# A four-stage residual kernel in fp32: first copy, GpSimd low parts, bank reads and layer norm rows at the seam between blocks

## The diff under test

GpSimd's weight low parts are cut into pieces (up weights in four, down weights and the staged matrices in two), and its sums of the next block's first weights are made right behind the feed-forward, with those weights loaded earlier. The first copy of product 0 waits for the first of the four low parts in place of all four. The differences T1, T2 and T3 read z of the second half from its PSUM bank, adding the bias there, in place of ScalarE's copy in SBUF; the output rows' matmuls wait for these reads. At the seam the layer norm rows 0 and 1 come ahead of the last low parts, and each of the first four products waits for the row of its own bank. The gate's first terms move one quad later, and the matmul of the gate's weights two tiles earlier.

```diff
 # sync: loads(GATE_AT + 2) ahead of the wait for gate_term; then, if nxt,
+                    for s in range(2):
+                        sp.wait_ge(up_split, passes + PASSES - 1 + s)
+                        up_weight(s, bass.ds(expert1, 1), 0)
 ...
 def up_rest(s, blk, q):
-                pool.tensor_tensor(flat(w_lo[s])[:, 0:OPERANDS], raw[s][:, :, :].rearrange("p s n -> p (s n)"),
-                                   flat(w_hi[s])[:, 0:OPERANDS].bitcast(F32), ALU.subtract).then_inc(up_split, 1)
+                for at in (slice(0, 2), slice(2, 4), slice(4, 6), slice(6, 7)):
+                    cols = slice(at.start * PAIR, at.stop * PAIR)
+                    ins = pool.tensor_tensor(flat(w_lo[s])[:, cols], raw[s][:, at, :].rearrange("p s n -> p (s n)"),
+                                             flat(w_hi[s])[:, cols].bitcast(F32), ALU.subtract)
+                ins.then_inc(up_split, 1)
 ...
 # gpsimd, end of body
+                if nxt:
+                    combine(0, blk + 1, 0)
+                    combine(1, blk + 1, 0)
                 for i in range(TT):
                     inverse_std(blk * (HV * TT) + i, i)
                 if nxt:
-                    pool.wait_ge(temp_done, blk * (HV * KT) + HV * KT)
-                    combine(0, blk + 1, 0)
                     up_rest(0, blk + 1, 0)
-                    combine(1, blk + 1, 0)
 ...
 def up(s, blk, q, first=False):
+                def row_free(i):
+                    if not (isinstance(blk, int) and blk == 0):
+                        pe.wait_ge(scaled_ready, blk * (HV * TT) - TT + i)
                 if first:
                     pe.wait_ge(z_ready, blk * (HV * KT) + HV * KT)
-                    if not (isinstance(blk, int) and blk == 0):
-                        pe.wait_ge(scaled_ready, blk * (HV * TT))
+                    pe.wait_ge(t_sum_ready, blk * 8 + 2)
+                    row_free(1)
                 product(X0, s, A11, lambda k: zed(k, 0))
 ...                                   # row_free(2), (3), (4) ahead of the products in X1, X2, X3
 # tensor, gate's weights
-                down(blk, last, 1, 1, no_wait, start=False, tiles=((0, 2), (0, 3), (1, 0), (1, 1)))
+                down(blk, last, 1, 1, no_wait, start=False, tiles=((0, 2), (0, 3)))
                 pe.wait_ge(gate_norm, blk * 2 + 2)
 ...
 # tensor, out_rows(1)
+                            pe.wait_ge(t_sum_ready, blk * 8 + 8 + (2, 4, 7, 7)[i])
 # scalar, copy_first
-                            act.wait_ge(p_lo_ready, (blk * NQ + q) * 4)
+                            act.wait_ge(p_lo_ready, (blk * NQ + q) * 4 - 3)
 # vector, combos
-                    dve.tensor_tensor(t_sum(j, k), a, b, ALU.subtract).then_inc(t_sum_ready, 1)
+                    dve.scalar_tensor_tensor(t_sum(j, k), ps[:, Z_BANK + m, :], c_col[:, bass.ds(row, 1), m:m + 1].rearrange("p a k -> p (a k)"), other,
+                                             ALU.add, ALU.subtract).then_inc(t_sum_ready, 1)
 ...
+                low((T4, 0), (T2, 0), (T2, 1), (T3, 0), (T3, 1))
+                for i in range(2):
+                    norm(i)
+                low((T4, 1),)
+                norm(2)
+                z_low(2)
+                norm(3)
+                z_low(3)
 # vector, quad: gate_terms(0) right behind sums(0, q) of quad GATE_AT + 1, before at the end of quad GATE_AT
```

More of the change, by code:

```diff
@@ L367, in body @@
                 loads(GATE_AT + 1, shared, QF)
+                loads(GATE_AT + 2, shared, QF)
                 sp.wait_ge(gate_term, blk * 2 * KT + KT)
                 load_g0(1)
-                loads(GATE_AT + 2, shared, QF)
+                if nxt:
+                    row1, j1 = row_of(blk + 1)
+                    expert1 = load_id(2, row1, 4)
+                    for s in range(2):
+                        sp.wait_ge(up_split, passes + PASSES - 1 + s)
+                        up_weight(s, bass.ds(expert1, 1), 0)
                 sp.wait_ge(up_done, (passes + PASSES - 1) * PRODUCTS)
@@ L380, in body @@
                     expert1 = load_id(2, row1, 4)
-                    for s in range(2):
-                        sp.wait_ge(up_split, passes + PASSES - 1 + s)
-                        up_weight(s, bass.ds(expert1, 1), 0)
                     sp.wait_ge(down_split, blk * NQ + NQ)
@@ L452, in up_rest @@
                 pool.wait_ge(up_hi_ready, blk * PASSES + 2 * q + s + 1)
-                pool.tensor_tensor(flat(w_lo[s])[:, 0:OPERANDS], raw[s][:, :, :].rearrange("p s n -> p (s n)"),
-                                   flat(w_hi[s])[:, 0:OPERANDS].bitcast(F32), ALU.subtract).then_inc(up_split, 1)
+                for at in (slice(0, 2), slice(2, 4), slice(4, 6), slice(6, 7)):
[3 more added lines that the diff above has]
+                ins.then_inc(up_split, 1)
             def down_rest(blk, q, side):
                 pool.wait_ge(down_hi_ready, blk * NQ + q + 1)
-                at = slice(2 * side, 2 * side + 2)
-                pool.tensor_tensor(w_lo[2][:, at, :], raw[2][:, :, :], w_hi[2][:, at, :].bitcast(F32), ALU.subtract).then_inc(down_split, 1)
+                for f in range(2):
+                    ins = pool.tensor_tensor(w_lo[2][:, 2 * side + f, :], raw[2][:, f, :], w_hi[2][:, 2 * side + f, :].bitcast(F32), ALU.subtract)
+                ins.then_inc(down_split, 1)
             def part_rest(n):
                 pool.wait_ge(part_hi, n + 1)
-                pool.tensor_tensor(part_raw, part_raw, part_hi_out, ALU.subtract).then_inc(part_split, 1)
+                for f in range(2):
+                    ins = pool.tensor_tensor(part_raw[:, f, :], part_raw[:, f, :], part_hi_out[:, f, :], ALU.subtract)
+                ins.then_inc(part_split, 1)
             def inverse_std(n, i):
@@ L625, in up @@
                 if first:
+                    row_free(2)
                     pe.wait_ge(t_lo_ready, blk * 10 + 5)
@@ L630, in up @@
                 if first:
+                    row_free(3)
                     pe.wait_ge(t_lo_ready, blk * 10 + 7)
@@ L634, in up @@
                 product(X2, s, S3, lambda k: t_parts(T3, k))
+                if first:
+                    row_free(4)
                 product(X3, s, S1, lambda k: t_parts(T1, k))
@@ L697, in body @@
                 mm.then_inc(logits_done, 1)
-                down(blk, last, 1, 1, no_wait, start=False, tiles=((0, 2), (0, 3), (1, 0), (1, 1)))
+                down(blk, last, 1, 1, no_wait, start=False, tiles=((0, 2), (0, 3)))
                 pe.wait_ge(gate_norm, blk * 2 + 2)
                 pe.matmul(ps[:, GATE_W_BANK, 0:2], ones_row[:, :], gate_s[:, 6:8], start=True, stop=True).then_inc(gate_w_done, 1)
-                down(blk, last, 1, 1, no_wait, start=False, tiles=((1, 2), (1, 3)))
+                down(blk, last, 1, 1, no_wait, start=False, tiles=((1, 0), (1, 1), (1, 2), (1, 3)))
                 for h in range(HV):
@@ L1201, in x_lo, with combos, new, last_sum @@
                 dve.tensor_tensor(lo, xs(h), hi.bitcast(F32), ALU.subtract).then_inc(x_lo_ready, 1)
-            def combos(blk):
+            def combos(blk, norm=lambda i: None):
                 def z(m, h):
                     return tile(acc[:, 1], m, h)
-                def new(j, k, a, b, after=None):
+                row = blk // BPB if isinstance(blk, int) else dve.snap(blk // BPB)
+                def new(j, k, m, other, after=None):
                     if after is not None:
                         dve.wait_ge(t_sum_ready, blk * 8 + after)
-                    dve.tensor_tensor(t_sum(j, k), a, b, ALU.subtract).then_inc(t_sum_ready, 1)
+                    dve.scalar_tensor_tensor(t_sum(j, k), ps[:, Z_BANK + m, :], c_col[:, bass.ds(row, 1), m:m + 1].rearrange("p a k -> p (a k)"), other,
+                                             ALU.add, ALU.subtract).then_inc(t_sum_ready, 1)
+                def last_sum(k, after):
+                    dve.wait_ge(t_sum_ready, blk * 8 + after)
+                    dve.tensor_tensor(t_sum(T4, k), z(2 + k, 0), t_sum(T2, k), ALU.subtract).then_inc(t_sum_ready, 1)
                 def arrived(m):
@@ L1221, in rest, with low, z_low @@
                     dve.tensor_tensor(parts[1], value, parts[0].bitcast(F32), ALU.subtract).then_inc(t_lo_ready, 1)
+                def low(*which):
+                    for j, k in which:
+                        rest(t_sum(j, k), t_parts(j, k))
+                def z_low(m):
+                    rest(z(m, 1), (tile(z_hi, m, 1), tile(z_lo, m, 1)))
                 arrived(0)
-                new(T1, 0, z(0, 1), z(0, 0))
+                new(T1, 0, 0, z(0, 0))
                 arrived(1)
-                new(T1, 1, z(1, 1), z(1, 0))
+                new(T1, 1, 1, z(1, 0))
                 arrived(2)
[L1228 to L1232, removed]
-                arrived(3)
[L1234 to L1241, removed]
+                new(T3, 0, 2, z(0, 1))
+                new(T2, 0, 2, t_sum(T1, 0), 2)
+                last_sum(0, 4)
+                low((T1, 0), (T1, 1))
```

(21 more changed lines are left out.)

## The computation

```python
x = x + einsum(x, W0[cat]) + b0[cat]                      # a matrix by category
x = x + einsum(einsum(x, A[lang]), B[lang]) + emb[lang]   # rank 16
# two gated feed-forwards (D = 512, FF = 2048), mixed by a softmax over two logits of token 0
share  = (gelu(x @ sWi0) * (x @ sWi1)) @ sWo
expert = (gelu(x @ Wi0[e]) * (x @ Wi1[e])) @ Wo[e]
w = softmax(relu(concat(expert[:, 0], share[:, 0]) @ g0) @ g1)
x = x + expert * w[0] + share * w[1]
# recurrent block: causal averages, gates, output matrix, layer norm over the 512 features
out = (gelu(x @ Wsoma) * sigmoid(temporal @ Wtemp)) @ Wout
x = x + (out - mean(out)) / sqrt(var(out) + 1e-5) * gamma + beta
```

## Baseline

| what | value |
|---|---|
| median of 3 runs | 2672.15 us (2671.61 to 2672.56) |
| profiled execution | 2672.4 us, span 2670.6 us |
| TensorE matmul busy (PE) | 2554.1 us, 96% of the span, 11184 instructions |
| VectorE busy (DVE) | 1954.5 us, 73% |
| GpSimd busy (POOL) | 1169.8 us, 44% |
| ScalarE busy (ACT) | 966.2 us, 36% |
| granted TensorE clock, mean | 0.986 |
| mean start-to-start of 48 matmuls without a gap (662.83 to 673.71 us) | 0.227 us |
| weight low part on GpSimd, 128x1792 (L453), 64 of each buffer | mean 4073 and 4335 ns |
| weight sum on GpSimd, 128x256, beside no VectorE work and at its longest | 0.73 and 1.18 us |
| value low part on VectorE, 128x512 (L1335), x256 | mean 1347 ns |

### One profiled run, no edit

How to read it: one execution, slowest core, us unless ns; L and a number is a source line. 1 busy time by engine, 2 the same in 40 slices (tenths; PEclk the granted TensorE clock), 3 DMA queues, 4 the chain that set the end, 5 groups by cost and what they waited for, 6 DMA issues and landing times. The chain is left out here.

```text
span 2670.6 us, 33393 instructions
## 1 busy us (share of the span) xinstructions
PE 2554.1 (96%) x11184; PEld 2088.0 (78%) x11184; DVE 1954.5 (73%) x2789; ACT 966.2 (36%) x1304; POOL 1169.8 (44%) x767
## 2 busy tenths in 40 slices
PE   6999999999899999999989999999998999999998
PEld 5788888877677888877767788887776788888786
DVE  7677777768767776776877776777777767777677
ACT  5333333343433333334343333332444333333342
POOL 3666665400365565530045555553005555564300
PEclk9999999999999999999989999999999999999999
DMA  5222322123111112121311111212221111121220
GB/s 173 95 95 101 115 98 71 71 87 135 47 56 48 47 55 70 48 100 74 127 45 52 50 53 55 71 39 103 103 95 48 56 56 55 47 69 46 102 83 32
DMA packets 66653, 198.37 MB, mean 74 GB/s; under 512 B 8118, under 2 KB 8630, under 8 KB 60150
## 3 DMA queue, kind: packets, MB, share of 16 engines
q1 hardware_dynamic: 66550, 197.12, 21.0%
HBM read 174.03 MB, written 23.07 MB: 74 GB/s over the span
## 5 line engine op out<-in xcount | busy, mean ns | idle before, releaser
L1305 DVE TENSOR_TENSOR act<-ps,act 128x512 f32<-128x512 f32 x576 | 389.8, 686 | 116.9 <-PE ps L525 96.9
L453 POOL TENSOR_TENSOR w_lo_b<-raw_b,w_hi_b 128x1792 fp32r<-128x1792 f32 x64 | 277.4, 4335 | 441.7 <-ACT w_hi_b L854 441.7
L523 PE MATMUL ps<-p_hi,w_lo_c 128*128 128x512 f32 x1024 | 400.0, 391 | 0.0
L525 PE MATMUL ps<-p_hi,w_hi_c 128*128 128x512 f32 x1024 | 398.8, 389 | 0.0
L524 PE MATMUL ps<-p_lo,w_hi_c 128*128 128x512 f32 x1024 | 398.8, 389 | 0.0
L957 ACT ACTIVATE p_hi<-units 128x512 fp32r<-128x512 f32 x256 | 160.3, 628 | 641.2 <-DVE units L1311 459.7
L523 PE MATMUL ps<-z_hi,w_lo_a 128*128 128x512 f32 x768 | 310.8, 405 | 77.3 <-DVE act L1540 30.7
L453 POOL TENSOR_TENSOR w_lo_a<-raw_a,w_hi_a 128x1792 fp32r<-128x1792 f32 x64 | 260.6, 4073 | 247.0 <-ACT w_hi_a L854 247.0
L1335 DVE TENSOR_TENSOR p_lo<-units,p_hi 128x512 fp32r<-128x512 f32 x256 | 339.4, 1347 | 26.5 <-ACT p_hi L957 20.2
L1342 DVE TENSOR_TENSOR acc<-ps,acc 128x512 f32<-128x512 f32 x480 | 303.6, 681 | 0.7
L524 PE MATMUL ps<-z_lo,w_hi_a 128*128 128x512 f32 x768 | 303.2, 395 | 0.0
(11 more groups left out here) (241 smaller groups left out, 5120.2 us busy)
## 6 DMA issues: line engine op xcount, KB each, us to landing
raw_a<-Wi_in SPq DMA_DIRECT2D x64, 512.0 KB, 3.3
raw_b<-Wi_in SPq DMA_DIRECT2D x64, 512.0 KB, 3.3
raw_c<-Wo_in SPq DMA_DIRECT2D x64, 512.0 KB, 3.6
wide<-g_in SPq DMA_DIRECT2D x8, 1024.0 KB, 5.8
w_hi_a<-pre_hi SPq DMA_DIRECT2D x8, 1024.0 KB, 4.8
w_lo_a<-pre_lo SPq DMA_DIRECT2D x8, 1024.0 KB, 7.6
w_hi_b<-pre_hi SPq DMA_DIRECT2D x8, 1024.0 KB, 4.8
w_lo_b<-pre_lo SPq DMA_DIRECT2D x8, 1024.0 KB, 7.0
```

Of the source, the lines that this page charges most:

```text
L453: pool.tensor_tensor(flat(w_lo[s])[:, 0:OPERANDS], raw[s][:, :, :].rearrange("p s n -> p (s n)"), flat(w_hi[s])[:, 0:OPERANDS].bitcast(F32 ...
L523: pe.matmul(dst, w[1], v[0], start=first, stop=False)
L525: return pe.matmul(dst, w[0], v[0], start=False, stop=last)
L1305: dve.tensor_tensor(dst, ps[:, bank, :], other, ALU.add).then_inc(sum_ready, 1)
```

## On the chip

Faster: a run takes 2.6% less time than it did.

The changed kernel takes 2601.44 us (median of 4 runs, 2600.0 to 2602.3) against 2671.95 us for the kernel before in the same session: 70.5 us less, ratio 0.9735 with a 95% interval of 0.9718 to 0.9752. The profiled execution has a span of 2598.7 us, 71.9 us less than before.

What follows compares the result with a forecast made beforehand. The prediction took TensorE, busy 96% of the span, to bound the kernel. Seams 21, first copies 23, gate 2 and earlier differences 1 summed to 47 us, about 2625; it predicted 2626 us, range 2611 to 2645.

Steps and rivals of the forecast that it cites:

- the opening one: Whole kernel: TensorE is busy 96% of the span, so a change gains what it takes out of TensorE's own waits.
- At a seam TensorE needs only row 0: Three block seams: the first product needs only row 0, about 1.7 us waiting for row 3; 7 us each, 21 us.
- VectorE loses its blocking: At seams: VectorE escapes GpSimd's 4.2 us low part and eight sums; row 0 at about 707, row 3 at 716.
- In the loop two low parts of 5.15 us shrink: Loop quads: VectorE gets in between pieces, the copy waits less, the fifth product goes ahead; 23 of 28.9 us back.
- The gate returns 2 of 6.7 us: At the gate: a shorter path to its weights returns perhaps 2 of 6.7 us of TensorE's waits.
- The earlier differences before block 0 return 1 us: Before block 0: differences made earlier return perhaps 1 us.
- The rival, weights that come late in 60 quads: Some 60 quads: pieces delay weights, about 0.8 us each, 48 us, ending about 2673; within 0.2%: 0.03, slower: 0.03.

## Looking back

### Why the prediction missed: the direction held, the gain was half as large again

The main cause of the measured 70.5 us: TensorE no longer waits for VectorE's small operations, which had stood behind GpSimd's 4 us operations, and of which TensorE had waited for the last where the first was enough. Counted by how late TensorE's matmuls start (without a gap one starts every 0.227 us), it shows in three places: 29.8 us less lost at the three seams between blocks, 32.5 us in the quads of the feed-forward, 14.0 us around the gate; 6.4 us more are lost in the recurrent stages. No single part carries it. On the kernel before, GpSimd's low parts cut into pieces gave 40.0 us alone, the first copy that waits for one low part in place of four 19.8, and the changes at the seam (bank reads, the new order, each product waiting for its own row) 19.5; undone in the changed kernel, the pieces cost about 13 us, the copy 8, and the rows freed one by one 8. In these three runs the recurrent stages lost 3.2 to 6.4 us less than in the changed kernel, so each part is worth that much more at the places where it acts. GpSimd's earlier sums and the gate's moves were not run by themselves.

**The step that failed** is the opening one: that the change gains what it takes out of TensorE's own waits, read from the list of waits. The prediction's terms, 47 us, come close to the 48.4 us by which recorded idle fell, in part by luck: in recorded idle the seams gave 24.1 us net (21 forecast), the copies 19.7 (23), the gate 9.1 (2), and two waits in the recurrent stages grew by 4.9, for which there was no term. The other 23.5 us came out of time that the profile counts as matmul work, a term that the prediction left out. They are of two kinds.
- Short waits. Records of matmuls overlap (0.39 us long, a start every 0.227), so the first 0.16 us of each wait, and a short wait altogether, count as busy. In the other quads of the feed-forward TensorE lost 16.1 us in waits of mostly 0.2 to 0.6 us each, of which 6.2 us are idle in the record; either the pieces alone or the early copy alone takes them to 1.0 us or less. The same hidden part of longer waits belongs here too. Summed over the trace, late starts of 0.6 us or less outside stretches of half clock fell by some 12 us, 11 of them in time that shows no idle.
- The clock. Behind idle times of 5 to 10 us the granted clock was half of full for a while ("half clock"): 0.83 in the 10 us behind the 9.96 us wait of the first seam and 0.66 in the 10 us with the 5.39 us wait of the second quad, and 1.00 at both places after the change. Counted by neighbouring matmuls that both start late by 0.16 to 0.27 us, half clock cost 18.9 us before and 8.6 after. With the wait for all four rows put back into the changed kernel, idle at the seams rose by 13.6 us, the clock in the 10 us around the first of them was 0.66, and matmul time rose by 5.4 us.

These are the clock rows, windows of 10 us (busy times and counts by engine, then the clock); first of the kernel before, at the seam and in the second quad, then of the changed kernel, whose seam wait lies in the first window and whose second quad in the second:

```profile
720.00:730.00 10.00, 9.69 (x36) 7.89 (x37) 4.18 (x7) 3.80 (x5) 7.93 (x7) 0.83 0.41 131
750.00:760.00 10.00, 7.66 (x23) 6.13 (x24) 6.29 (x9) 3.48 (x6) 5.92 (x5) 0.66 0.33 105
```

```profile
700.00:710.00 10.00, 8.54 (x37) 6.69 (x37) 9.10 (x15) 4.18 (x6) 6.33 (x7) 1.00 0.40 132
720.00:730.00 10.00, 7.91 (x33) 5.67 (x32) 9.19 (x11) 5.44 (x7) 8.11 (x8) 1.00 0.16 52
```

Point by point:
- *At a seam TensorE needs only row 0, and some 1.7 us of waiting for row 3 remain; 7 us gained each, 21 in all.* The mechanism and its times were right: at the first seam the first row was scaled 3.1 us before TensorE got there, the fourth 5.9 us after, and the wait was 1.46 us; weights that came late cost 0.6 to 0.9 us where 1 was expected. The gain was 29.8 us, since time lost to half clock behind the 10 us waits came back as well.
- *VectorE loses its blocking because of the pieces and the reads from the bank.* For the bank reads this holds: three differences took 0.75 us each. For the pieces at the old seam it does not: with pieces alone the seams stayed at 30.7 us of waiting. Only together with the bank reads and with the sums made earlier do they help there: with whole low parts in the changed kernel the seams lose 16.5 us, with pieces 8.0. How much of that needs the bank reads and how much the earlier sums is open.
- *In the loop two low parts of 5.15 us shrink, the fifth product goes ahead, 23 of 28.9 us come back.* The mechanism held: two low parts take 2.39 us now. Recorded waits for the copy fell from 28.9 to 3.9 us, and waits for VectorE's sums of 5.3 us came in their place, 19.7 us net where 23 were forecast. With the hidden waits and the clock the quads gave 32.5 us.
- *The gate returns 2 of 6.7 us.* Mis-sized: 14.0 us were gained there. The waits for the first blended tile fell by 5.4 us, about 1.35 us in each of four blocks, the time of the two tiles that the gate's matmul was moved ahead of. The rest is a delay that the prediction did not price: before, the gate's first terms stood at the end of a quad, ahead of VectorE's sums, and took 2.8 us there; TensorE waited 3.7 us in all for the sums behind them, and not at all now. With the pieces alone that stretch already fell from 19.5 to 11.6 us; with whole low parts in the changed kernel it is at 6.0 us, and at 5.5 with the pieces, while the early copy alone (18.2) and the seam alone (19.4) change little there. So the pieces take most of this delay away without the moves, and the moves without the pieces.
- *The earlier differences before block 0 return 1 us.* Not seen: the setup loses 14.9 us, 15.0 before.
- *The rival, weights that come late in 60 quads,* did not happen. GpSimd's low parts became longer (a mean of 4.7 and 5.9 us for four pieces, 4.1 and 4.3 whole), but TensorE waited for them three times only, in the second quads behind the three seams, 2.2 us in all.

### What to carry to other kernels

Where one engine is busy nearly all the time, take its loss from the spacing of its instructions' starts, and not only from the idle times of the record: short waits and a lowered clock are both booked as work. Cut a long operation of the engine that shares a memory path into pieces where a short one of the other engine is waited for; look at where the collision goes, since it can move without getting shorter. Parts that act on the same wait do not add: here the pieces and the early copy each cleared the short waits of the loop alone.

### What the runs showed of the hardware

- A VectorE operation with both inputs in SBUF stood behind a whole GpSimd operation (3.77 us in place of 0.68; two low parts 5.15 us in place of 1.3), and got its turn between pieces (2.39 us for the two). One that reads PSUM and SBUF was not held up: a difference from the bank took 0.74 and 0.75 us beside GpSimd's pieces, the same beside a whole operation of 4.21 us (with the changes at the seam alone), and 0.75 beside none. The Trainium skill, SBUF — State Buffer, section Who interferes with whom, says that a VectorE instruction with two SBUF inputs contends with a GpSimd instruction that reads SBUF; its section SBUF: two separate sides says that whichever of the two starts first keeps the shared pair of ports for its whole instruction. The traces agree, with the 3.77, 5.15 and 2.39 us above.
- Pieces cost GpSimd little by themselves: four took 4.49 us at 795.2 us in the changed kernel, where the whole operation takes 4.06, and 6.13 us where VectorE's low parts came between.
- In the middle of each of the first three recurrent stages TensorE idles for about 2.3 us, and the wait for z's low part (L1515 before, L1550 now) ends 25.2 to 25.3 us after that in every run. In some blocks a stretch of half clock, which costs TensorE about 1.6 us, lies between the two: the wait is then only 1.5 to 1.7 us long, and nothing is lost by the clock. In the others the wait is 3.1 to 3.3 us long, and a stretch of half clock may follow it, which is lost time. In the first block of the kernel before, the granted clock was 0.83 in the 10 us behind the idle time and 1.00 in the 6 us behind the wait; in the changed kernel it was 1.00 and 0.72. The last block has the same at its wait for L1547, now L1582 (2.8 and 4.4 us). The kernel before had no such stretch behind these waits and the changed one had it in all four blocks; these are the 6.4 us that the recurrent stages lost. Which of the two happens is not explained: it goes with no single part of the change in these runs.
